# The delta recurrence in chunks of 64 tokens, with both sequences on the partitions

**Profiler page.** One profiled execution on the slowest core, in us unless ns is written; L12 is line 12 of the kernel. 1 busy time (PEld: TensorE's weight loads), 2 busy tenths in 40 slices (PEclk: granted clock), 3 DMA queues, 4 the chain that ended last, 5 costly groups with the idle time before them and its releaser, 6 DMA issues. The chain is left out here.

```text
span 1416.8 us, 20531 instructions
## 1 busy us (share of the span) xinstructions
PE 1222.3 (86%) x7498; PEld 995.5 (70%) x7498; DVE 648.9 (46%) x1241; ACT 502.4 (35%) x958; POOL 500.0 (35%) x524
## 2 busy tenths in 40 slices
PE   4999999999989949999942684999999999769797
PEld 2767776776778549999930233999999998645475
DVE  5233333333223567777718863332333333266644
ACT  3444444443410337777711342212122221113221
POOL 1233233233210246666437403444344443102400
PEclk9899999999999969999976786999999999879899
DMA  4100000000030027877543100000000000061482
GB/s 149 45 23 22 12 22 11 22 11 22 1 99 1 30 77 198 226 226 228 166 157 93 41 1 1 1 1 1 1 1 0 0 1 1 8 189 38 118 246 71
DMA packets 51162, 90.62 MB, mean 64 GB/s; under 512 B 8674, under 2 KB 29731, under 8 KB 50723
## 3 DMA queue, kind: packets, MB, share of 16 engines
q1 hardware_dynamic: 28704, 52.90, 12.2%
q0 software_dynamic: 7680, 21.24, 6.1%
q10 hardware_dynamic: 14722, 15.74, 3.2%
HBM read 73.84 MB, written 16.01 MB: 63 GB/s over the span
## 5 line engine op out<-in xcount | busy, mean ns | idle before, releaser
L571 POOL TENSOR_TENSOR pr<-pr,inv 128x128 f32<-128x128 f32 (+3 forms) x128 | 88.0, 719 | 228.3 <-DVE inv L530 228.3
L1198 POOL DMA_INDIRECT xe<-h_rows,ids x90 | 101.5, 1127 | 41.9 <-POOL ids L1194 23.6
L524 DVE TENSOR_REDUCE nmax<-ps 128x1 f32<-128x512 f32 (+3 forms) x128 | 56.9, 486 | 113.3 <-PE ps L443 113.3
L2245 ACT ACTIVATE pp<-ps 128x768 f32<-128x768 f32 x48 | 38.9, 810 | 192.1 <-PE ps L2164 192.1
L618 ACT ACTIVATE pr<-ps,nmax 128x512 f32<-128x512 f32 (+3 forms) x128 | 66.3, 525 | 81.9 <-DVE nmax L524 81.8
L475 PE MATMUL ps<-pt,h 128*128 128x512 f32 (+3 forms) x256 | 75.5, 438 | 11.5 <-DVE pt L537 10.4
L440 PE MATMUL ps<-kT,qT 128*128 128x512 f32 (+3 forms) x256 | 84.9, 454 | 0.0
L2291 DVE TENSOR_TENSOR xx<-xx,ps 128x768 f32<-128x768 f32 x40 | 38.2, 954 | 86.3 <-PE ps L2164 86.2
L2164 PE MATMUL ps<-pp,yy 128*128 128x128 f32 x480 | 72.7, 309 | 4.5 <-ACT pp L2245 4.5
L475 PEld LDWEIGHTS ps<-pt,h 128*128 128x128 f32 x256 | 47.2, 189 | 41.7 <-issue 29.6
L2164 PE MATMUL ps<-yy,pp 128*128 128x128 f32 x576 | 75.5, 283 | 0.9 <-ACT pp L2245 0.9
(11 more groups left out here) (308 smaller groups left out, 3000.7 us busy)
## 6 DMA issues: line engine op xcount, KB each, us to landing
y_rows<-ye ACTq DMA_DIRECT2D x32, 384.0 KB, 5.1
wgu<-in_w_gu SPq DMA_DIRECT2D x32, 368.0 KB, 4.5
wgu<-in_w_gu SPq DMA_DIRECT2D x32, 352.0 KB
w<-in_w_qkv SPq DMA_DIRECT2D x16, 384.0 KB, 3.0
wd<-in_w_down SPq DMA_DIRECT2D x32, 176.0 KB
wd<-in_w_down SPq DMA_DIRECT2D x32, 128.0 KB, 4.8
wm<-in_wmod ACTq DMA_DIRECT2D x6, 512.0 KB, 9.1
h_rows<-h SPq DMA_DIRECT2D x2, 1024.0 KB, 4.5
```

The source lines that it names most:

```text
L524: last = nc.vector.tensor_reduce(nmax[:, b, q:q + 1], k.ps[:, S0 + n, col:col + (q + 1) * P], axis=X, op=ALU.max, negate=True)
L571: last = nc.gpsimd.tensor_tensor(s, s, inv[:, b, q:q + 1].broadcast_to([P, (q + 1) * P]), ALU.mult)
L1198: nc.gpsimd.indirect_dma_start(out=xe[:, slot, s], out_offset=None, in_=h_dram, in_offset=bass.IndirectOffsetOnAxis(ap=ids[:, slot, s:s + ...
```

**Old kernel.**

- time, median of 3 runs: 1412.91 us (1412.39 to 1420.87)
- profiled execution, its own time: 1418.91 us
- its span in the trace: 1416.8 us
- mean granted TensorE clock: 0.917
- TensorE busy: 1222.3 us (86%), 7498 matmuls
- VectorE, ScalarE, GpSimd busy: 648.9, 502.4, 500.0 us

**Computes.**

```python
q = _short_conv(x @ Wq.T, conv_q_w).reshape(B, T, H, DK)     # 4 taps over time, then silu
k = _short_conv(x @ Wk.T, conv_k_w).reshape(B, T, H, DK)
v = _short_conv(x @ Wv.T, conv_v_w).reshape(B, T, H, DV)
q = _l2norm(q) * DK ** (-0.5)
k = _l2norm(k)
g = -jnp.exp(A_log) * jax.nn.softplus(x @ Wa.T + dt_bias)
beta = jax.nn.sigmoid(x @ Wb.T)

def step(S, inp):
    q_t, k_t, v_t, g_t, b_t = inp
    S = S * jnp.exp(g_t)[..., None, None]
    delta = (v_t - jnp.einsum('bhk,bhkv->bhv', k_t, S)) * b_t[..., None]
    S = S + k_t[..., None] * delta[:, :, None, :]
    return (S, jnp.einsum('bhk,bhkv->bhv', q_t, S))
```

**Change tried.** A tile is now 64 tokens of both sequences, the first on partitions 0 to 63, the second on 64 to 127, so that x comes in as (sequence, 64 tokens) on the partitions and eight tiles in time. The recurrence has five levels instead of six; every product is, for each head, two of 64x64 on opposite quarters of the array. Two tiles in time are worked side by side, the loops are written out, and P, X and Y of each side have a PSUM bank each, with two more banks for the rest. The decay is one product for all heads. The convolution works on 128 tokens of both sequences with three columns ahead of them: 32 units instead of 16. The modulation rows are computed once for both sequences, since each sequence has its own partitions, and masks, the experts' places and the stores follow the new layout.

```diff
-LEVELS = [2, 4, 8, 16, 32, 64]
+HALO = TAPS - 1
+J = P // B
+LEVELS = [2, 4, 8, 16, 32]

 # modulation rows, once in each layer
-    FILLS = [(b, c) for c in range(NMOD // 512) for b in range(B)]
+    CHUNKS = NMOD // 512
...
-        for n, (b, c) in enumerate(self.FILLS):
+        for c in range(self.CHUNKS):
             pe.wait_ge(self.w_in[c], 16)
             for kt in range(KT):
-                last = self.nc.tensor.matmul(self.k.ps[:, n, :], self.rep[:, kt * B + b, :],
+                last = self.nc.tensor.matmul(self.k.ps[:, c, :], self.rep[:, kt],
                                              self.wm[:, kt, 512 * c:512 * c + 512], start=kt == 0, stop=kt == KT - 1)

 # convolution
                     for kt in range(KT):
-                        last = nc.tensor.matmul(k.ps[0:CH, XB + m % 2, :], wq[:, kt, c * CH:(c + 1) * CH],
-                                                k.hT[:, kt, b * T:(b + 1) * T], start=kt == 0, stop=kt == KT - 1)
+                        last = nc.tensor.matmul(projected(m), wq[:, kt, c * CH:(c + 1) * CH],
+                                                hT[:, kt, :, r * P:(r + 1) * P + HALO],
+                                                start=kt == 0, stop=kt == KT - 1)
...
-                    for q in range(TB):
-                        last = nc.tensor.transpose(k.ps[:, TBK + m % 2, q * CH:(q + 1) * CH], cv[:, m % 2, q * P:(q + 1) * P],
-                                                   k.identf[0:CH, 0:CH])
+                    for q in range(2):
+                        for b in range(B):
+                            last = nc.tensor.matmul(k.ps[b * J:(b + 1) * J, TBK + m % 2, q * CH:(q + 1) * CH],
+                                                    cv[:, m % 2, b, q * J:(q + 1) * J], k.identf[0:CH, 0:CH],
+                                                    start=True, stop=True)
...
                     for kt in range(KT):
-                        last = nc.tensor.matmul(k.ps[:, GB + t % 2, 0:NGAB], k.hT[:, kt, t * P:(t + 1) * P],
-                                                wg[:, kt], start=kt == 0, stop=kt == KT - 1)
+                        for b in range(B):
+                            last = nc.tensor.matmul(k.ps[b * J:(b + 1) * J, GB + t % 2, 0:NGAB], hT[:, kt, b, at:at + J],
+                                                    wg[:, kt], start=kt == 0, stop=kt == KT - 1)
...
                     for back in range(1, TAPS):
-                        ins = v.scalar_tensor_tensor(y[:, back:], x[:, 0:T - back], cw[:, c, TAPS - 1 - back:TAPS - back],
-                                                     y[:, back:], ALU.mult, ALU.add)
+                        ins = v.scalar_tensor_tensor(y, x[:, :, HALO - back:HALO - back + P],
+                                                     cw[:, c, TAPS - 1 - back:TAPS - back], y, ALU.mult, ALU.add)

 # recurrence
-                def product(b, name, lhsT, rhs):
-
+                def product(name, n, s, lhsT, rhs, out_rows=rows, i=0):
+                    o = bank(name, n, s, i)
                     for h in range(DH):
-                        last = nc.tensor.matmul(at_head(b, name, h), lhsT(h), rhs(h), start=True, stop=True)
-                    is_full(last, b, name)
+                        for b in range(B):
+                            last = nc.tensor.matmul(head(o, h, out_rows[b]), lhsT(h, b), rhs(h, b), start=True,
+                                                    stop=True)
+                    is_full(last, name, n, s, i)
...
+                def level_p(n, s, i):
+                    pe.wait_ge(lev_done[s], n * NL + i + 1)
+                    if i:
+                        wait_used(pe, "X", n, s, i - 1)
+                    else:
+                        wait_used(pe, "x0", n, s)
+                    product("P", n, s, lambda h, b: head(lev[s][:, (n * NL + i) % RING], h, rows[b]),
+                            lambda h, b: head(xx[s][:, n % 2], h, rows[b]), i=i)
+
+                def level_xy(n, s, i):
+                    wait_used(pe, "P", n, s, i)
+                    wait_free(pe, "Y", n, s, i)
+                    if i < NL - 1:
+                        product("X", n, s, lambda h, b: head(yy[s][:, n % 2], h, rows[b]),
+                                lambda h, b: head(pp[s], h, rows[b]), i=i)
+                    product("Y", n, s, lambda h, b: head(pp[s], h, rows[b]),
+                            lambda h, b: head(yy[s][:, n % 2], h, rows[b]), i=i)
...
+                def out(n, s):
+                    wait_free(pe, "out", n, s)
+                    o = bank("out", n, s)
+                    nc.tensor.matmul(o, k.identb, zero[:], start=True, stop=False)
+                    for h in range(DH):
+                        for b in range(B):
+                            nc.tensor.matmul(head(o, h, rows[b]), head_T(qsT[s][:, n % 2], 2 + b, h, b),
+                                             head(state[s], h, krows[b]), start=False, stop=False)
+                    wait_used(pe, "kq", n, s)
+                    for h in range(DH):
+                        for b in range(B):
+                            last = nc.tensor.matmul(head(o, h, rows[b]), head(mt[s][:, n % 2], h, rows[b]),
+                                                    head(de[s], h, rows[b]), start=False, stop=h == DH - 1)
+                    is_full(last, "out", n, s)
```

More of the change, by code:

```diff
@@ L69 @@
 _at = 0
-for _n, _w in (("ident", P), ("future", P), ("past", P), ("before", P), ("ones", P), ("iota", P)):
+for _n, _w in (("ident", P), ("future", P), ("past", J), ("before", P), ("earlier", P), ("later", P), ("iota", P)):
     CB[_n] = (_at, _at + _w)
@@ L926, in _ @@
                 pe.wait_ge(sel_done, 1)
[L927 to L933, removed]
+                nc.tensor.matmul(k.ps[:, LOGITS, 0:NT * E], before, selb[:].rearrange("p t e -> p (t e)"),
+                                 start=True, stop=False)
+                for u in range(NT - 1):
+                    nc.tensor.matmul(k.ps[:, LOGITS, (u + 1) * E:NT * E], earlier,
+                                     selb[:, u:u + 1].broadcast_to([P, NT - 1 - u, E]), start=False, stop=False)
+                for u in range(1, NT):
+                    last = nc.tensor.matmul(k.ps[:, LOGITS, 0:u * E], later,
+                                            selb[:, u:u + 1].broadcast_to([P, u, E]), start=False, stop=u == NT - 1)
                 last.then_inc(place_full, 1)
@@ new lines, in delta_stage, with turns, do, pair @@
+    PAIRS_OF_CHUNKS = NT // 2
+    def turns(steps):
+        def do(name, n, s, *i):
+            if name in steps and 0 <= n < PAIRS_OF_CHUNKS:
+                steps[name](n, s, *i)
+        def pair(n):
+            end, begin = n - 1, n + 1
+            do("prepare", begin, 0)
+            for i in range(NL):
+                do("P", n, 0, i)
+                if i == 0:
+                    do("x0", n, 1)
+                if i == 1:
+                    do("delta", end, 0)
+                if i == 2:
+                    do("tq0", begin, 0)
+                if i == 3:
+                    do("tk0", begin, 1)
+                if i == 4:
+                    do("tq1", begin, 1)
+                do("P", n, 1, i)
+                if i == 0:
+                    do("w1T", end, 0)
+                    do("prepare", begin, 1)
+                if i == 1:
+                    do("w1", end, 1)
+                    do("tk1", begin, 0)
+                if i == 2:
+                    do("delta", end, 1)
+                    do("tq1", begin, 0)
+                if i == 3:
+                    do("kk", begin, 0)
+                if i == 4:
+                    do("kk", begin, 1)
+                do("XY", n, 0, i)
+                if i == 0:
+                    do("w1", end, 0)
+                if i == 1:
+                    do("state", end, 0)
+                if i == 2:
+                    do("state", end, 1)
+                if i == 3:
+                    do("kq", begin, 0)
+                    do("tk1", begin, 1)
+                if i == 4:
+                    do("kq", begin, 1)
+                do("XY", n, 1, i)
+                if i == 0:
+                    do("w1T", end, 1)
+                    do("tk0", begin, 0)
+                if i == 1:
+                    do("out", end, 0)
+                    do("decay", begin, 0)
+                if i == 2:
+                    do("out", end, 1)
+                    do("decay", begin, 1)
+                if i == 3:
+                    do("tq0", begin, 1)
+                if i == 4:
+                    do("x0", begin, 0)
+        for s in range(2):
+            do("prepare", 0, s)
+            for name in ("tk0", "tk1", "tq0", "tq1", "decay", "kk", "kq"):
+                do(name, 0, s)
+            if s == 0:
+                do("x0", 0, s)
+        for n in range(PAIRS_OF_CHUNKS):
+            pair(n)
+        last = PAIRS_OF_CHUNKS - 1
+        for name in ("w1T", "w1", "delta", "state", "out"):
+            do(name, last, 0)
```

(144 more changed lines are left out.)

551 lines of the change are left out of this document (196 added, 355 removed).

**Outcome.** Faster: a run takes 10.8% less time than it did.

The kernel with the change takes 1262.26 us (median of 4 runs, 1259.76 to 1263.82) against 1412.94 us, a ratio of 0.8917 with a 95% interval of 0.8884 to 0.8949: 151 us less. The profiled execution took 1259.76 us, its span is 1258.0 us. Some executions of a kernel come in a slower state, and the ratios of this document leave them out.

The account below looks back on a forecast made before the run. The prediction took TensorE to bound the recurrence. From 1413 us it took 70 us for the recurrence, added 9 us for the convolution and took 5 us for the modulation matmuls: 1347 us, range 1265 to 1430 us.

Parts of the forecast that it names:

- That TensorE's time bounds the recurrence: Recurrence: TensorE is the limit, busy 98.28 of 100 us between 1000 and 1100 us, with 767 matmuls of 130 ns each.
- The count of instructions, 2,688 to 4,544: Recurrence: a tile goes from 336 matmul instructions to about 568, over eight tiles 2,688 against 4,544.
- The price of one, forecast at 58 ns on average: Recurrence: one small matmul averages 58 ns, giving 264 us; the change pays if one takes under 77 ns.
- 55 ns for a lone small matmul at the full clock: Recurrence: estimate from 12 instructions in 1.49 us, near 110 ns each, taken to be at the half clock.
- some overlap: Recurrence: overlap of the two halves, set with half-clock time and short evacuation waits, moves 55 ns to 58 ns.
- The first and last tiles, 16 us that nothing covers: Recurrence: 16 us added to 264 us for the uncovered chain of the first and last tiles, 280 us in all.
- The recurrence before, 350 us: Recurrence of the kernel before: 2,688 matmuls at 130 ns are 350 us, so 280 us would be 70 us less.
- The convolution, 9 us more: Ahead of the recurrence: VectorE steps go from 36 to 43 us, TensorE's turning from 64 to 256 instructions; 9 us added.
- The modulation rows, 5 us less: At the start: 24 modulation matmuls, 13.33 us, become 12, saving 5 us.
- The slower case, small matmuls that keep the half clock: Recurrence: at 85 ns on average, 386 + 16 us, kernel about 1469 us; slower by over 1% had chance 0.17.
- The faster case, near 1260 us if the halves truly run together: Recurrence: if both halves truly run together, waits between engines bind instead and the kernel could near 1260 us; no separate chance.

**Why the prediction was right in direction and wrong in size.**

The main cause of the outcome is that the small matmuls of the two sequences, issued in turn on opposite quarters of TensorE's array, run over each other and keep the full clock. In that order, the paired one, neighbouring small matmuls start 29 to 35 ns apart, and the kernel takes 1262 us. With the same matmuls in runs on one quarter, the unpaired order, they start 43 to 57 ns apart at the full clock and about 97 ns apart at the half clock; the kernel then takes 1416 us, a ratio of 1.001 (0.9976 to 1.0043) to the kernel before. Of the 155 us of TensorE's time between the two orders some 80 us are the overlap and some 75 us the clock, by estimate. Without that order the smaller matrices and the sixth level left out still shorten the recurrence, from 375 to 348 us in the traces, but the longer convolution ahead of it takes that back.

- **That TensorE's time bounds the recurrence**: right, before (354 of 375 us busy) and after (95% busy between 905 and 1040 us of the new kernel).
- **The count of instructions, 2,688 to 4,544**: right to the instruction.
- **The price of one, forecast at 58 ns on average: this is the step that failed.** It measured 39 ns over the recurrence. The base of it, 55 ns for a lone small matmul at the full clock, came near what neighbours on one quarter take (43 to 57 ns), with some luck: the row it was halved from, 128 rows and 32 columns of weights, took 65 ns once it ran at the full clock. What was wrong was the weight given to the overlap: "some overlap" took off next to nothing, where it takes off about a third (56 ns an instruction over a stretch of the unpaired order at the full clock, 38 ns in the paired one). The rows before held no two matmuls in turn on opposite quarters, so nothing there priced it, and it should have widened the range downwards.
- **The first and last tiles, 16 us that nothing covers**: about right. TensorE's idle time in the recurrence was 20.6 us (197.1 less 176.55), half of it in the first 22.5 us. So the recurrence took 197 us, not 280: 83 us too much.
- **The recurrence before, 350 us**: too short, a second and smaller error in the same term. That is 2,688 matmuls at 130 ns with no idle time, while the 280 us set against it hold 16 us of it. The trace has 375 us from 862 to 1237 us, of which TensorE is busy 354. So the saving was forecast at 70 us and came to 178 us: 83 us of the gap lie after the change and 25 us before it. The convolution, below, takes back 15 us, and 8 us are the difference between the profiled executions and the medians; that leaves the 85 us by which the forecast missed.
- **The convolution, 9 us more**: too small; the stage grew by 24 us. Its three steps on VectorE came as forecast (46.0 us for an estimated 43). Left out was the hand-over from unit to unit: with 32 short units instead of 16, VectorE's waits for ScalarE's first tap doubled from 14.0 to 28.1 us. The two sizes add up to the growth; no run set them apart.
- **The modulation rows, 5 us less**: right, 5.1 us at the start of the attention's loop.
- **The slower case, small matmuls that keep the half clock**: it didn't happen in the kernel, but it is real. With neighbours on one quarter the granted clock was 0.69 over the recurrence and 0.50 in its last 113 us, with TensorE 98% busy there. Yet the same order also ran at 0.99 for 60 us with TensorE as busy. So the order decides whether the half clock comes in the long run, and what brings it at one moment and not at another stays open.
- **The faster case, near 1260 us if the halves truly run together**: this is what came, in time and in the overlap, though not with waits between engines as the bound. It had been set at the edge of the range instead of in its middle.

Working two tiles side by side was not weighed in the forecast and isn't worth much: with the tiles of a pair one after the other the kernel took 1268 us.

**What to carry to other kernels.**

When matrices fill a quarter of TensorE's array, issue neighbouring matmuls to opposite quarters; the order inside the loop was worth 154 us here, with no other change. Different columns of the array are enough: two matmuls of 64 columns in turn on the two column halves took 345 ns where one of 128 columns took 333 ns, though both used all 128 rows. Keep matmuls of one height in runs: turns between 32 and 64 rows doubled their price (65 ns for 33) and cost the new kernel 15 us, and sorting turns of 32 and 128 rows made the kernel before 19 us faster by one small edit. When a VectorE chain is cut into smaller units to suit a new layout, count the hand-overs between engines as well as the longer sum of its steps (here, by the traces, 14 us more of waits beside 10 us more of work).

**What the runs showed of the hardware.**

- Two float32 matmuls of 64x64 with 64 moving columns, on opposite quarters and writing to the upper and lower partitions of the same PSUM bank, overlap: 29 to 35 ns an instruction against 43 to 57 ns in runs on one quarter, at the full clock.
- Two float32 matmuls of 128 rows and 64 columns with 396 moving columns, in turn on the two column halves, overlap too: 173 ns an instruction, where one of 128x128 takes 333 ns.
- A busy TensorE isn't a TensorE at its full clock. With the small matmuls in runs on one quarter, the granted clock was 0.50 over 60 us of which 58.66 were busy, and 0.99 over another 60 us of which 59.33 were busy. With neighbours on opposite quarters it was 0.99 over 135 us, of which 128.86 were busy.
- In the kernel before, the half clock came in the outputs, where matmuls of 32 and 128 rows take turns at about 180 to 310 ns each: some 44 us of it from 905 to 1200 us. With the two heights in runs it was some 14 us, and the product behind the output looked at took 1.60 us instead of 2.68 us. In the new layout, turns between 32 and 64 rows doubled the output's time, and the half clock followed two of the eight outputs, with a granted clock of 0.52 and 0.53.
